# VectorE takes maxima of absolute activations over 4 or 8 channel blocks in one operation, in place of ScalarE's absolute values

## The diff under test

ScalarE's absolute values and their two buffers go; a pad of the same size (`fpad`) keeps the places of the other buffers. VectorE reads the silu results where they lie: one `tensor_reduce` with absolute values takes the maximum over 8 blocks (4 pairs) or 4 blocks (2 pairs). Its access pattern goes over the 512 tokens and, innermost, over the blocks, which lie 512 elements (2048 bytes) apart. There are five such reduces a quarter, three of 8 blocks and two of 4; from the second on, each is followed by a maximum of 128 x 512 with the running one. The GpSimd copies of `chain_edges` wait for the last reduce instead of the last absolute value.

```diff
+    AMAX = ((4, 4, 4, 2, 2), (2, 4, 4, 4, 2), (4, 4, 4, 2, 2),
+            (4, 2, 4, 4, 2))
+
+    def amax_end(q, k):
+        return sum(AMAX[q][:k + 1]) - 1
...
-            b.ab = [sb(f"fab{i}", [128, 1024], F32) for i in range(2)]
+            sb("fpad", [128, 2048], F32)
...
-        def amax(q, hp):
+        def amax(q, k):
             P = 4 * f + q
-            dve.wait_ge(S.y_a, n_pair(f, q, hp))
-            a = FB.ab[hp % 2][:, :]
-            if hp == 0:
+            n = AMAX[q][k]
+            end = amax_end(q, k)
+            y = bass.AP(FB.big, yslot(q, 2 * (end + 1 - n)) * 512,
+                        [[32 * 1024, 128], [1, 512], [512, 2 * n]])
+            dve.wait_ge(S.si_a, n_pair(f, q, end))
+            if k == 0:
                 if P > 0:
                     dve.wait_ge(S.ch_p, 2 * P - 1)
-                dve.tensor_copy(FB.acc[:, :], a).then_inc(S.mx_v, 1)
+                dst = FB.acc[:, 0:512]
             else:
-                dve.wait_ge(S.mx_v, 17 * P + hp)
-                dve.tensor_tensor(FB.acc[:, :], FB.acc[:, :], a, ALU.max
-                                  ).then_inc(S.mx_v, 1)
-            if hp == 15:
-                dve.wait_ge(S.mx_v, 17 * P + 16)
+                dve.wait_ge(S.mx_v, 9 * P + 2 * k - 1)
+                dst = FB.acc[:, 512:1024]
+            dve.tensor_reduce(dst, y, axis=AX.X, op=ALU.max,
+                              apply_absolute_value=True
+                              ).then_inc(S.mx_v, 1)
+            if k > 0:
+                dve.wait_ge(S.mx_v, 9 * P + 2 * k)
                 dve.tensor_tensor(FB.acc[:, 0:512], FB.acc[:, 0:512],
                                   FB.acc[:, 512:1024], ALU.max
                                   ).then_inc(S.mx_v, 1)
+
+        def amax_at(q, hc):
+            for k in range(4):
+                if hc == 2 * amax_end(q, k) + 4:
+                    amax(q, k)
...
-                    if hc % 2 == 0 and hc >= 4:
-                        amax(s, hc // 2 - 2)
+                    amax_at(s, hc)
...
-                amax(s, 14)
-                amax(s, 15)
+                amax(s, 4)
                 chain_max(s)
...
-        def absolute(q, hp):
-            n = n_pair(f, q, hp)
-            act.wait_ge(S.si_a, n)
-            if n > 2:
-                act.wait_ge(S.mx_v, 17 * (4 * f + q) + hp - 1 if hp >= 2
-                            else 17 * (4 * f + q) - 2 + hp)
-            act.activation(FB.ab[hp % 2][:, :], f_ypair(q, hp), AF.Abs
-                           ).then_inc(S.y_a, 1)
...
-                    elif hc >= 3:
-                        absolute(s, hc // 2 - 1)
...
-            pool.wait_ge(S.y_a, 16 * (4 * f + q + 1))
+            pool.wait_ge(S.mx_v, 9 * (4 * f + q) + 8)
```

More of the change, by code:

```diff
@@ L127, in build_program @@
     S.si_a = sem("s_si_a")
-    S.y_a = sem("s_y_a")
     S.mx_v = sem("s_mx_v")
@@ L858, in chain_max @@
                   ([(0, 2 * (q - 1) + 1)] if q > 0 else [])
-            dve.wait_ge(S.mx_v, 17 * (4 * f + q + 1))
+            dve.wait_ge(S.mx_v, 9 * (4 * f + q + 1))
             dve.wait_ge(S.e_v, 7 * f + 7)
@@ L945, in ffn_dve @@
                     w2_abs(k)
-            if hc % 2 == 0 and hc >= 4:
-                amax(0, hc // 2 - 2)
+            amax_at(0, hc)
             if first and hc == 28:
@@ L961, in ffn_dve @@
         edges()
-        amax(0, 14)
+        amax(0, 4)
         edge_max()
-        amax(0, 15)
         chain_max(0)
@@ L1199, in ffn_act @@
                 silu(0, hc // 2 - 1)
-            elif hc >= 3:
-                absolute(0, hc // 2 - 1)
             if hc in (1, 3, 5, 7):
@@ L1208, in ffn_act @@
         silu(0, 15)
-        absolute(0, 15)
         act.wait_ge(S.e_v, 7 * f + 6)
@@ L1237, in ffn_act @@
                 silu(s, 15)
-                absolute(s, 15)
                 chain_inv(s)
```

## What the kernel has to compute

```python
def act_quant(x):
    scale = 127.0 / jnp.clip(jnp.max(jnp.abs(x), axis=-1, keepdims=True), 1e-05)
    return jnp.clip(jnp.round(x * scale), -128, 127) / scale

def bit_linear(x, w):          # weight_quant: ternary weights
    return jnp.einsum('bsd,hd->bsh', act_quant(x), weight_quant(w))

h = bit_linear(x, w1)                          # 1024 -> 4096 channels
h = depthwise_conv1d(h.transpose(0, 2, 1), conv_w, conv_b).transpose(0, 2, 1)
h = _silu(h)
return bit_linear(h, w2)                       # 4096 -> 1024 channels

x = x + 0.5 * _L0_ffn_ref(_layernorm(x), ...)
x = x + _L0_attn_ref(_layernorm(x), ...)
x = x + 0.5 * _L0_ffn_ref(_layernorm(x), ...)
```

## Baseline

| | |
|---|---|
| time, median of 3 runs | 2867.91 us (2867.15 to 2869.11) |
| profiled execution, span of its slowest core | 2869.7 us |
| spans of its eight cores | 2851.9 to 2869.7 us |
| granted TensorE clock, mean of either die | 0.953 |
| TensorE busy | 2408.1 us (84%) |
| VectorE busy | 1823.4 us (64%) |
| ScalarE busy | 1686.0 us (59%) |
| GpSimd busy | 348.5 us (12%) |

### One profiled run, no edit

How to read it: one execution, slowest core, us unless ns; L and a number is a source line. 1 busy time by engine, 2 the same in 40 slices (tenths; PEclk the granted TensorE clock), 3 DMA queues, 4 the chain that set the end, 5 groups by cost and what they waited for, 6 DMA issues and landing times.

```text
span 2869.7 us, 38411 instructions; the slowest of 8 cores (2851.9 to 2869.7 us)
## 1 busy us (share of the span) xinstructions
PE 2408.1 (84%) x10996; PEld 1042.3 (36%) x10996; DVE 1823.4 (64%) x2767; ACT 1686.0 (59%) x2108; POOL 348.5 (12%) x283
## 2 busy tenths in 40 slices
PE   0556688996899999999999767668889999998998
PEld 0222233442333444444443323223334444443443
DVE  3586958773397777777778403578587733444445
ACT  3987957564325666666666662778575632444442
POOL 1100101000300100100100115201010013011111
PEclk9987999997999999999999998889999999999999
DMA  9557662548411201101101405432526475223233
GB/s 300 146 165 227 202 173 63 147 92 213 99 16 23 38 9 34 34 9 34 27 8 27 100 16 193 109 121 63 165 63 176 105 212 84 42 45 81 52 81 89
DMA packets 260952, 278.59 MB, mean 97 GB/s; under 512 B 173136, under 2 KB 176592, under 8 KB 260752
## 3 DMA queue, kind: packets, MB, share of 16 engines
q1 hardware_dynamic: 230608, 252.01, 31.1%
q0 software_dynamic: 29392, 23.80, 5.3%
q10 hardware_dynamic: 752, 0.33, 0.1%
HBM read 206.60 MB, written 39.98 MB: 86 GB/s over the span
## 4 chain that ended last, share of the span: by engine, by line
PE 56%; DVE 12%; DMA 10%; issue 10%; ACT 8%; POOL 2%; SPq 2%; DVEq 0%; ACTq 0%; POOLq 0%
PE fb L587 11%; PE aups L1625 8%; PE apps L1679 6%; PE asps L1663 6%; PE lb L2376 6%; PE fb L544 5%; PE ajps L1596 3%; PE lb L2398 3%; DVE fbig L799 3%; DVE amx L1749 2%; PE lb L2326 2%; DMA fbig<-wq 2%; DMA fbig<-w1h 2%; ACT fbig L1131 1%; DVE facc L817 1%
## 5 line engine op out<-in xcount | busy, mean ns | idle before, releaser
L1749 DVE TENSOR_REDUCE amx<-aups 128x1 f32<-128x512 f32 x1024 | 659.6, 685 | 166.1 <-PE aups L1625 161.5
L1861 ACT ACTIVATE aet<-asps 128x1024 bf16<-128x1024 f32 x512 | 521.1, 1024 | 232.1 <-PE asps L1663 229.1
L544 PE MATMUL fb<-fxsc,fw1r 128*128 128x512 bf16 x2048 | 522.5, 395 | 71.8 <-DVE fbig L803 53.5
L587 PE MATMUL fb<-fbig 128*128 128x512 fp8e4 x2048 | 495.2, 390 | 75.6 <-ACT fbig L1160 31.6
L1625 PE MATMUL aups<-ahd 128*128 128x512 bf16 x1024 | 353.9, 379 | 37.9 <-DVE amx L1749 15.2
L544 PEld LDWEIGHTS fb<-fxsc,fw1r 128*128 128x128 fp8e4 x2048 | 202.7, 101 | 343.5 <-issue 139.1
L587 PEld LDWEIGHTS fb<-fbig 128*128 128x128 bf16 x2048 | 203.6, 100 | 333.7 <-issue 110.4
L1679 PE MATMUL apps<-aet,avt 128*65 128x512 bf16 x1024 | 305.3, 379 | 16.2 <-ACT aet L1861 10.9
L1663 PE MATMUL asps<-ahd 128*128 128x512 bf16 x1024 | 304.9, 381 | 8.2 <-DMA ahd<-anmt 7.3
L799 DVE SCALAR_TENSOR_TENSOR fbig<-fb,cw2sb,fbig 128x511 f32<-128x511 f32 x256 | 190.8, 745 | 120.6 <-ACT fbig L1131 119.7
L1131 ACT ACTIVATE fbig<-fb,cbsb,cw2sb 128x512 f32<-128x512 f32 x256 | 197.1, 770 | 99.1 <-PE fb L544 94.8
(11 more groups left out here) (233 smaller groups left out, 2491.6 us busy)
## 6 DMA issues: line engine op xcount, KB each, us to landing
fw2f<-w2h SPq DMA_DIRECT2D x64, 512.0 KB, 5.2
fbig<-wq SPq DMA_DIRECT2D x120, 256.0 KB, 3.1
fw1r<-wq SPq DMA_DIRECT2D x112, 256.0 KB, 3.2
fbig<-w1h SPq DMA_DIRECT2D x32, 512.0 KB, 12.9
axtb<-xa SPq DMA_DIRECT2D x20, 512.0 KB, 7.1
fxt<-x SPq DMA_DIRECT2D x16, 512.0 KB, 10.1
fbig<-x SPq DMA_DIRECT2D x8, 1024.0 KB, 8.4
ahd<-aqkb SPq DMA_DIRECT2D x32, 256.0 KB, 4.6
```

The source lines that it names most:

```text
L544: m = pe.matmul(ps[:, :], sl[:, o + dc * 128:o + (dc + 1) * 128], xr[:, dc * 512:(dc + 1) * 512], start=(dc == 0), stop=(dc == DC - 1))
L587: m = pe.matmul(FB.bank[4 + tt][:, :], FB.xi2[:, hc * 512 + tt * 128: hc * 512 + (tt + 1) * 128], FB.w2r[H % 4][:, (hc % 4) * 512: (hc % 4 ...
L1749: dve.tensor_reduce(AB.mx[t % 2][:, c:c + 1], AB.ups[hh][:, :], axis=AX.X, op=ALU.max).then_inc(S.p1_v, 1)
L1861: act.activation(AB.et[g % 3][:, :], AB.sps[g % 2][:, :], AF.Exp, scale=0.125).then_inc(S.ex_a, 1)
```

## A guess before measuring

TensorE alone was taken to set the pace only in the last quarter; in middle quarters it mostly waits for VectorE to free PSUM banks. Net of ScalarE's relief, 2868 + 8 x 7.5 = 2928 us, between 2856 and 2985.

## Measured

Change in run time: +4.1%.

The changed kernel took 2985.01 and 2985.18 us, against 2867.53 us for the kernel before (median of 4 runs): the ratio is 1.041, with a 95% interval of 1.0389 to 1.043, or some 117 us. (Two more runs, at 3103 and 3164 us, had one die at a lower clock and are left out, as such runs are in all that follows; with them the median is 3044.33 us.) The change is clearly slower.

The account below looks back on a forecast made before the run.

Parts of the forecast that it names:

- A strided element costs more: VectorE's new reduces: 1.63 ns an element read from a reduce with step 24 bytes, against 1.01 ns contiguous.
- The guess that the wider step would cost rather more: VectorE's reduces with a step of 512 elements: up to twice the contiguous rate, or 37 us a quarter.
- VectorE gets 10 to 17 us more a quarter: VectorE's maxima: 20 us a quarter before, 30 us at 1.63 ns an element, up to 37 us.
- ScalarE's relief is 2 us a quarter, 16 in all: ScalarE loses 134 us of absolute values over eight quarters, but only 2 us a quarter shortens the kernel.
- Of VectorE's addition 9.5 us a quarter show, 7.5 net of the relief: Eight quarters: 9.5 us of VectorE's 10 to 17 us lengthen each; less ScalarE's 2 us, 7.5 us.
- the single operations of 7 to 8 us: VectorE's addition comes in single operations of 7 to 8 us, during which no PSUM bank is freed.
- The last quarter goes from 79 to between 79 and 86 us: Last quarter, paced by TensorE, busy all 79 us, with VectorE at 68.6: becomes VectorE's, at 79 to 86 us.
- The strongest way to the other side, a stride that costs nothing: VectorE's sum stays and ScalarE's relief of some 2 us a quarter gives 2850 us; faster by over 0.2%: chance 0.2.

## Afterwards

### Why the prediction was wrong

The prediction was 2928 us, within 2856 to 2985, and slower with a chance of 0.75. The direction was right. The time fell on the far edge, just outside: the measured loss is 117 us and the forecast was 60. The strided reads were foreseen and cost about what was put down for VectorE; what was put at nothing is that operations of 7 us hold up the convolutions and evictions queued behind them.

**The main cause.** VectorE reads float32 elements 2048 bytes apart at 1.68 ns each instead of 1.04. With the same operations reading contiguously the kernel took 2899 to 2902 us (1.0124 of before, interval 1.008 to 1.0167) instead of 2985 (1.041, 1.0389 to 1.043), so the stride is worth 82 us (0.0286 x 2867). With each operation cut into four it is worth 76 us, from 1.0283 to 1.0017.

**The second cause.** One operation now holds VectorE for 7.1 us, in which no convolution runs and no PSUM bank or eviction is done. Cutting each reduce into four pieces behind successive convolutions, with the same strided elements and nearly the same VectorE sum (1928.8 us against 1923.1), gave back 36 us (1.041 to 1.0283); with contiguous reads the same cut gave 31 us (1.0124 to 1.0017). And with ScalarE's absolute values left out, merely gathering the old contiguous maxima into rows of six, which hold VectorE for 7.3 to 7.9 us, cost 56 us, from 0.9953 to 1.015.

Step by step:

- *A strided element costs more.* It was read from one small reduce with a step of 24 bytes, at 1.63 ns an element, and that carried the forecast. The step of 2048 bytes measured 1.68 ns. The 1.63 is an estimate: its fixed cost came from a reduce that reads a PSUM bank, and with the fixed costs that the runs show (0.14 us for a contiguous reduce and 0.19 us for a strided one, what is left of 2274 and 3628 ns without the price of their 2048 elements) the same row gives 1.6 to 1.8 ns. The guess that the wider step would cost rather more, up to twice the contiguous rate, was wrong. The Trainium skill, page "Advanced Engine Details and Errata", section "SBUF Cachelines", says that SBUF is read in lines of 16 bytes and that accesses which each fall in a different line pay a penalty. The trace agrees: both steps leave the line at every element, and both cost 1.5 to 1.7 times the contiguous 1.04 ns.
- *VectorE gets 10 to 17 us more a quarter.* It got 31.4 - 20.0 = 11.4 us, inside the range, at its lower end.
- *ScalarE's relief is 2 us a quarter, 16 in all.* With ScalarE's absolute values left out alone the kernel was 13 us faster (0.9953, 0.9939 to 0.9966). This held, and it shows how little 121 us less busy time on that engine is worth. On core 4, 11.6 of the 18.8 us that the eight quarters gained by it lie in the first half of the first feed-forward, the only place where the prediction saw ScalarE last; the other 7 do not.
- *Of VectorE's addition 9.5 us a quarter show, 7.5 net of the relief.* This is the term that failed. The loss was 117 / 8 = 14.6 us a quarter, net; with the relief added back, (117 + 13) / 8 = 16.3 us, more than the whole 11.4 us that VectorE got. The prediction named the single operations of 7 to 8 us but priced VectorE's sum alone, as if the slack of the stage could be used at any time. Cutting the operations gave back 31 to 36 us, some 4 us a quarter, and that had no term. The strided elements alone cost 76 to 82 us, 9.5 to 10.2 us a quarter. That the 9.5 agrees with this is luck: it was meant as a part of 10 to 17 us, and what showed is nearly all of the 10.5 us a quarter that the stride adds to VectorE ((1.68 - 1.04) ns x 16,384 elements).
- *The last quarter goes from 79 to between 79 and 86 us.* This failed with it: the quarter was to grow by 0 to 7 us, to the length of VectorE's own work. Between its two evictions it went from 82.7 to 98.2 us, with VectorE busy only 84 of them. Of these 15.5 us, 12.7 are TensorE standing still: three times behind a reduce for a bank (1.28, 1.70 and 3.68 us) and once for the eviction that was queued behind the fourth reduce (6.90 us, of which 6.1 lie in this stretch; 0.26 us in the kernel before). The other 2.8 us are the same matmuls taking longer. From scale to scale, on core 4, the two last quarters grew by 19.1 us each and the other six by 10.6 us on average.
- *The strongest way to the other side, a stride that costs nothing.* Made true by contiguous reads, it would still not have given 2850 us: that kernel took about 2900, because its operations of 4.4 us still held up the rest. With them cut into four it took 2864 to 2871 us in seven runs and 2893 us in one.

What stays open is a remainder of 14 to 18 us (1.0017 less 0.9953 is 18, the medians of the runs differ by 14): contiguous and cut into pieces, the new maxima are still dearer than the old ones without ScalarE's part. VectorE's 16.5 us more busy time may be the reason; this was not tried.

### What to carry to other kernels

Price a reduce by its access pattern: look in the trace for any row of the same engine with a step over the same axis, even a tiny one, and take its cost per element from the difference to a contiguous row. Here a row of 0.49 us gave 1.6 to 1.8 ns, and 1.68 was measured. Then compare the longest single operation with the work that the other engines have in hand at the place where it is issued, not only the engine's sum with the stage: here 36 us lay in cutting the same work into pieces and spreading them. Look first at what stands ahead of an eviction or of another operation that a second engine is waiting for: a reduce and its maximum, 7.8 us together, left TensorE standing 6.90 us there, where a row of 7.3 us in the middle of the quarter cost 0.66 us.

### What the runs showed of the hardware

A strided float32 element of a VectorE reduce cost about the same at the two steps seen: 1.68 ns at 2048 bytes, from two lengths of the reduce, and an estimated 1.6 to 1.8 ns at 24 bytes, from one row, against 1.04 contiguous. I had expected the wider step to be dearer.

Two of the four stops of TensorE in that last quarter cost more than their length. After 3.68 us idle, the next eight matmuls took 3.09 us instead of 1.89, and the granted clock was 0.50 (the lower level, 1.2 GHz) from 640 to 643 us, where it had been 1.00. After 6.90 us idle, six matmuls took 2.72 us instead of 1.46, again at 0.50. After the stops of 1.28 and 1.70 us the next eight took 1.89 us as before. Over the whole program TensorE's busy time for the same 10,996 matmuls went from 2408.1 to 2443.1 us on the slowest core.
